# An expert layer's first units: weights of the shared expert brought forward, router steps rewritten and moved

## The chip, the cores and the metric

The kernel runs on one core of a Trainium2 chip. A core has five engines that run side by side, each through its own queue of instructions: TensorE (PE, matmuls), VectorE (DVE), ScalarE (ACT), GpSimd (POOL) and SyncE (SP, which here only issues transfers). They are held together by semaphores. The metric is the time of one execution on the device, in microseconds (us); lower is better.

## The reference: what is computed

Eight sequences of 64 tokens with 512 features (512 tokens, held as 4 tiles of 128) go through six residual blocks: attention over a context, 16-head self-attention, a layer of experts, attention over the same context with mask and gain, a wide self-attention, and three low-rank quantized blocks. The change lies in the experts, and at the end of the self-attention ahead of them:

```python
scores = softmax(xt @ gate_w.T)                       # 8 experts
top_vals, top_idx = lax.top_k(scores, 2)              # each token has two
for e in range(8): acc += c[:, e] * ((silu(xt @ w1[e] + b1[e]) * (xt @ w3[e] + b3[e])) @ w2[e] + b2[e])
z = (silu(xt @ sw1 + sb1) * (xt @ sw3 + sb3)) @ sw2 + sb2     # shared expert: all tokens
return acc + z
```

Here xt is the layer-normalised input. All weight matrices are 512x512 f32.

## The kernel before

Every f32 matrix is split into a rounded part ("hi", made by ACT with a Copy) and a rest ("lo", made by DVE or POOL with a subtraction), and each product is three matmuls, hi\*hi + lo\*hi + hi\*lo.

Stages follow each other, each in a block of its own that ends with all engines meeting: `att0` (`head_attention`), `ln2` (`layernorm`) and `moe` (`experts`). In `layernorm` DVE takes statistics, ACT a square root, DVE normalises four tiles (L118), PE transposes them (L144), ACT and DVE split them into `xT_hi` and `xT_lo` (L135, L124).

`experts` works in units of 128 tokens, 19 of them: 4 of the shared expert on all tokens (`SHARED`), 8 first ones, one for each routed expert (`NR`), and 7 more (`MORE`) for experts with more than 128 tokens. For a unit `u`, PE does `up(u)` (two products of 12 matmuls and one for the bias, into `ps_u`), `turn_hidden(u)` (transposes of the gated product `h`) and `down(u)` (12 matmuls and a bias, into `ps_y`). PE's order in its loop is: rows of unit u+1 turned (`turn_rows`, from unit 4 on), `down(u-1)`, `turn_hidden(u)`, `up(u+1)`. ACT makes `gated` (Silu) and `hT_hi`; DVE makes `h` (`hidden`) and `hT_lo` (`hidden_low`).

The tokens of routed units are gathered through DRAM: the router finds a slot for each token and choice (`slot_i`), POOL writes the 512 rows twice with 8 indirect transfers into `to_slots`, waits for them, and loads each unit's 128 rows into one of two buffers `xs`. So `turn_rows(4)` waits for the whole router, the 8 indirect transfers and a load.

The router on DVE: `choose` (maxima of the logits), `choose_two` (shares, and each expert's rank for a token by comparing all pairs), then PE counts with two matmuls how many tokens of a tile come before and in all (L1519, L1520), then `give_slots` on DVE. Every step of the router waits for the one before it.

Weights come in through 4 raw buffers in the order of the table `mats`, one 1 MB transfer each; load n waits until the matrix n-4 has been split (`w_ready`). Matrices 0 to 2 are the shared expert's, loaded by SP in `ln2`; ACT splits the first two ahead of the router's Exp, and DVE makes their rests around the logits. All orders are written out by hand.

Lines that matter: L1001 load, L1008 `high`, L1013 `low`, L1123 Exp, L1127 and L1380 biases, L1214 indirect transfers, L1176 loads of rows, L1263 `hidden`.

## Time and profile before

| | us |
|---|---|
| three runs: lowest, median, highest | 1716.18, 1717.49, 1719.4 |
| profiled execution: its time | 1714.58 |
| its span, first to last instruction | 1712.9 |
| PE busy in the span | 1586.9 (93%) |
| DVE, ACT, POOL busy | 958.6, 669.9, 290.8 |
| mean granted TensorE clock | 0.965 of full |

The span is what the rows can be added up in; the profiled execution's own time is 1.68 us more. Busy shares are averages over stages with different limits, so the stage of the change is read by itself below: it begins at 235.7 us, and PE meets the first routed unit's rows at 297.3 us.

### The profile page before, as it was taken

The page shows a single profiled execution, that of the slowest core. Times are in us where ns is not written, and L with a number is a line of the kernel's source. Part 1 is how long each engine was busy: PE and PEld are TensorE (multiplying, and loading weights), DVE is VectorE, ACT ScalarE, POOL GpSimd, SP SyncE. Part 2 cuts the span into 40 slices and gives each one's busy share as a digit, 9 for nine tenths or more (in the row PEclk, how much of TensorE's full clock was granted, in tenths as well). Part 3 has the DMA queues.
Part 4 walks back from the last instruction along what each step waited for, and adds up shares of the span by engine and source line. Part 5 has one row for each costly group of instructions (what it writes and reads, how often), then busy time and mean ns, then how long its engine had stood idle before and what let it go on. Part 6 is the DMA issues. An engine that isn't in the chain of part 4 may idle for free. (4 is left out here: it accounts for less than half of the span.)

```text
span 1712.9 us, 31322 instructions
## 1 busy us (share of the span) xinstructions
PE 1586.9 (93%) x13061; PEld 1242.4 (73%) x13061; DVE 958.6 (56%) x1747; ACT 669.9 (39%) x1004; POOL 290.8 (17%) x220
## 2 busy tenths in 40 slices
PE   6997867999979999999999999999996899997898
PEld 4454646888867878788787878878875787785565
DVE  3233565888645655464555546455565856344665
ACT  2223342677613525244352434435333313312553
POOL 0002212244310000000000000000002424314452
PEclk9998988999989999999999999999998999999899
DMA  9965034899730302112030211303003212212530
GB/s 351 369 239 183 24 129 159 294 366 375 265 96 20 98 1 78 40 49 69 20 98 1 78 40 40 78 18 92 15 2 124 99 66 72 99 38 76 171 117 25
DMA packets 92171, 195.83 MB, mean 114 GB/s; under 512 B 11496, under 2 KB 46952, under 8 KB 83711
## 3 DMA queue, kind: packets, MB, share of 16 engines
q1 hardware_dynamic: 88990, 183.68, 33.0%
q0 software_dynamic: 3040, 10.15, 1.5%
q8 instruction: 104, 1.70, 0.4%
q14 instruction: 37, 0.30, 0.1%
HBM read 182.61 MB, written 11.20 MB: 113 GB/s over the span
## 5 line engine op out<-in xcount | busy, mean ns | idle before, releaser
L1786 DVE CUSTOM_DVE_ANT_0 ahead_pr<-cross_ps_s,ahead_mask 128x400 f32<-128x400 f32 (+2 forms) x256 | 134.5, 570 | 76.8 <-PE cross_ps_s L1918 76.4
L1907 PE MATMUL cross_ps_r<-ahead_wv_hi,ahead_T_hi 128*128 128x512 f32 (+1 forms) x416 | 170.1, 409 | 2.5 <-PEq L71 2.5
L1898 PE MATMUL cross_ps_r<-ahead_T_hi,ahead_wk_hi 128*128 128x400 f32 (+1 forms) x480 | 171.6, 358 | 0.0
L1898 PE MATMUL cross_ps_r<-ahead_T_lo,ahead_wk_hi 128*128 128x400 f32 (+1 forms) x480 | 166.0, 346 | 0.0
L1898 PE MATMUL cross_ps_r<-ahead_T_hi,ahead_wk_lo 128*128 128x400 f32 (+1 forms) x480 | 165.6, 345 | 0.0
L1907 PE MATMUL cross_ps_r<-ahead_wv_hi,ahead_T_lo 128*128 128x512 f32 (+1 forms) x416 | 163.9, 394 | 0.0
L1907 PE MATMUL cross_ps_r<-ahead_wv_lo,ahead_T_hi 128*128 128x512 f32 (+1 forms) x416 | 163.8, 394 | 0.0
L1699 ACT ACTIVATE ahead_keys<-cross_ps_r,ahead_bk 128x400 f32<-128x400 f32 (+1 forms) x120 | 71.5, 595 | 215.7 <-PE cross_ps_r L1898 215.5
L1776 DVE TENSOR_TENSOR ahead_vals<-cross_ps_r,ahead_bv 128x512 f32<-128x512 f32 (+1 forms) x104 | 71.6, 689 | 143.7 <-PE cross_ps_r L1907 140.7
L1718 ACT ACTIVATE ahead_pT<-cross_ps_r 128x512 f32<-128x512 f32 (+1 forms) x184 | 88.5, 514 | 161.5 <-PE cross_ps_r L1930 160.9
L2471 POOL TENSOR_SCALAR ahead_mask<-ahead_mask 128x1601 f32<-128x1601 int32 x8 | 18.7, 2339 | 702.2 <-DMA ahead_mask<-in_mask 680.6
L1705 ACT ACTIVATE ahead_pr<-ahead_pr,ahead_nmax 128x1601 f32<-128x1601 f32 x64 | 103.9, 1626 | 72.0 <-DVE ahead_nmax L1793 72.0
L1802 DVE SCALAR_TENSOR_TENSOR ahead_pr<-ahead_pr,ahead_rinv,ahead_gn 128x1601 f32<-128x1601 f32 x64 | 127.4, 1990 | 2.8
L1930 PE MATMUL cross_ps_r<-all_ident,ahead_pr 128*128 128x128 f32 (+1 forms) x832 | 116.2, 277 | 5.2 <-ACT ahead_keys L1699 3.3
L1013 DVE TENSOR_TENSOR moe_w_lo<-moe_raw,moe_w_hi 128x2048 fp32r<-128x2048 f32 x48 | 110.1, 2296 | 16.9 <-ACT moe_w_hi L1008 16.9
L1930 PEld LDWEIGHTS cross_ps_r<-all_ident,ahead_pr 128*128 128x128 f32 (+1 forms) x832 | 94.3, 140 | 21.0 <-ACT ahead_keys L1699 5.0
L1898 PEld LDWEIGHTS cross_ps_r<-ahead_T_hi,ahead_wk_hi 128*128 128x128 f32 x480 | 90.3, 188 | 19.5 <-issue 13.1
L1907 PEld LDWEIGHTS cross_ps_r<-ahead_wv_hi,ahead_T_hi 128*128 128x128 f32 (+1 forms) x416 | 76.4, 184 | 30.7 <-issue 7.9
L1008 ACT ACTIVATE moe_w_hi<-moe_raw 128x2048 fp32r<-128x2048 f32 x48 | 91.5, 1913 | 4.6 <-DMA moe_raw<-in_w 4.6
L1907 PEld LDWEIGHTS cross_ps_r<-ahead_wv_hi,ahead_T_lo 128*128 128x128 f32 (+1 forms) x416 | 76.4, 184 | 19.9
L1898 PEld LDWEIGHTS cross_ps_r<-ahead_T_lo,ahead_wk_hi 128*128 128x128 f32 x480 | 90.2, 188 | 0.3
L1898 PEld LDWEIGHTS cross_ps_r<-ahead_T_hi,ahead_wk_lo 128*128 128x128 f32 x480 | 90.4, 188 | 0.0
(401 smaller groups left out, 3258.0 us busy)
## 6 DMA issues: line engine op xcount, KB each, us to landing
moe_raw<-in_w SPq DMA_DIRECT2D x48, 1024.0 KB, 6.7
ctx_raw_T<-in_ctxT SPq DMA_DIRECT2D x24, 1024.0 KB, 14.4
ahead_raw_T<-in_ctxT SPq DMA_DIRECT2D x43, 400.0 KB, 4.0
ctx_rows_first<-in_ctxN SPq DMA_DIRECT2D x8, 1024.0 KB, 9.6
att_raw_v<-in_a_wv SPq DMA_DIRECT2D x8, 1024.0 KB
att_raw_o<-in_a_wo SPq DMA_DIRECT2D x16, 512.0 KB, 4.5
ahead_raw_T<-in_ctxT SPq DMA_DIRECT2D x16, 402.0 KB, 6.5
ahead_mask<-in_mask SPq DMA_DIRECT2D x16, 400.2 KB, 5.3
```

The lines of the kernel that those rows point to most:

```text
L1008: act.activation(w_hi[i][w % 2][:, :, :], raw[n % RAW][:, :, :], ACT.Copy).then_inc(w_hi_ready, 1)
L1013: dve.tensor_tensor(w_lo[i][w % 2][:, :, :], raw[n % RAW][:, :, :], as_f32(w_hi[i][w % 2][:, :, :]), ALU.subtract).then_inc(w_ready, 1)
L1699: act.activation(keys_sb[:, a, chunk(c)], ps_r[:, bank_of["k", b, gg, c, a], 0:CHW[c]], ACT.Identity, bias=bk[:, 2 * gg + a:2 * gg + a + 1 ...
L1705: act.activation(pr[:, h, :], pr[:, h, :], ACT.Exp, bias=nmax[:, h:h + 1], accum_out=rsum[:, h:h + 1]).then_inc(exp_ready, 1)
L1718: act.activation(pT[0:JR[j0], n % SLOTS, u, 0:j1 - j0, :], ps_r[0:JR[j0], bank_of["t", b, gg, jg, u], 0:(j1 - j0) * P].rearrange("p (j q) ...
L1776: dve.tensor_tensor(vals_sb[0:r, j, :], ps_r[0:r, bank_of["v", b, j], :], bv[0:r, :], ALU.add).then_inc(v_ready, 1)
L1786: dve.tensor_tensor_reduce(pr[:, h, cols], ps_s[:, h, 0:CHV[c]], neg[:, cols], 1.0, LOW, ALU.add, ALU.max, cmax[:, h, c:c + 1]).then_inc(m ...
L1802: dve.scalar_tensor_tensor(out=pr[:, h, :], in0=pr[:, h, :], scalar=rinv[:, h:h + 1], in1=gn[:, :], op0=ALU.mult, op1=ALU.mult).then_inc(s ...
L1898: mm = pe.matmul(ps_r[:, at, 0:CHW[c]], w, t, start=(k == 0 and n == 0), stop=(k == KT - 1 and n == 2))
L1907: mm = pe.matmul(ps_r[0:r, at, :], t, w, start=(k == 0 and n == 0), stop=(k == KT - 1 and n == 2))
L1930: mm = pe.transpose(ps_r[0:JR[j], at, (j - j0) * P:(j - j0) * P + P], pr[:, u, j * P:j * P + JR[j]], ident[:, :])
L2471: pool.tensor_scalar(self.neg, self.mask[:, :], -1.0, 1.0e9, ALU.add, ALU.mult).then_inc(self.neg_ready, 1)
```

## The change

- The shared expert's three matrices are loaded in `att0` (after its weights have all been split), into raw buffers at a fixed address; in `ln2` SP loads only the small inputs and matrix 3. ACT splits matrix 0 ahead of the square root of `ln2` and matrix 1 behind it; POOL makes half of matrix 0's rest when the tiles are normalised; DVE makes the rest in halves in `moe`.
- The biases are split ahead of the Exp, except `b2`, which now lies in an `xs` buffer and comes last.
- `choose_two` compares all tiles in one instruction each; `part` (the two shares) is computed later.
- PE counts with one matmul and four that add into the same bank, ahead of `turn_hidden(0)`; `give_slots` becomes shorter, and stands ahead of `hidden_low(0)` and the third matrix's rest; what is not needed for `slot_i` is `give_owners`, behind `hidden_low(1)`.

```diff
 layernorm:  pool:
                 on_pool(pool)
+                if last_on_pool is not None:
+                    pool.wait_ge(xn_ready, NT)
+                    last_on_pool(pool)
             act:
+            if first_on_act is not None:
+                first_on_act(act)
             act.wait_ge(var_ready, 1)
 head_attention, sync:
                 load_qk(sp, 3)
+                sp.wait_ge(wqk_ready, NG)
+                sp.wait_ge(wv_ready, 1)
+                sp.wait_ge(wo_ready, OS)
+                sp.wait_ge(qk_done, 2 * NG)
+                load_after(sp)
 experts:
-            load(sp, 1)
-            load(sp, 2)
+            load(sp, 3)
...
+        def late_pool(pool):
+            pool.wait_ge(w_hi_ready, 1)
+            low_half(pool, 0, 0, UPPER).then_inc(first_low_ready, 1)
-        norm(prefetch, None, early_pool)
+        norm(prefetch, lambda act: high(act, 0, 1), early_pool, None, lambda act: high(act, 0, 0), late_pool)
 pool:
             pool.wait_ge(scattered, 16 * 2 * NT)
-            pool.wait_ge(spared, NR + MORE)
+            pool.wait_ge(bias_ready, 3)
 choose_two:
-                for t in range(NT):
-                    ...
+                other = pr[:, :, :].unsqueeze(2).to_broadcast([P, NT, NR, NR])
+                own = pr[:, :, :].unsqueeze(3).to_broadcast([P, NT, NR, NR])
+                dve.tensor_tensor(beats[:, :, :, :], other, own, ALU.is_gt)
...
 give_slots:
-                for t in range(NT):
-                    tt(counts[:, t + 1, :], counts[:, t, :], totals[:, t, :], ALU.add)
+                total = ps_places[:, NT, :]
+                dve.scalar_tensor_tensor(out=pos[:, :, :], in0=over_tokens(number[:, :]), scalar=float(P), in1=ps_places[:, 0:NT, :],
+                                         op0=ALU.mult, op1=ALU.add)
...
 dve:
+            low_half(dve, 0, 0, LOWER).then_inc(w_ready, 1)
+            low_half(dve, 0, 1, UPPER)
             dve.wait_ge(logits_done, 1)
...
             choose()
-            low(dve, 0, 1)
+            low_half(dve, 0, 1, LOWER).then_inc(w_ready, 1)
+            bias_low(0, ps_x[0:NE, :])
+            bias_low(1, ps_h[0:NE, :])
             choose_two()
             hidden(0)
+            give_slots()
             hidden_low(0)
+            bias_low(2, b2_sb)
             low(dve, 0, 2)
-            give_slots()
...
 pe, up:
+                    if u == 0 and i == 0:
+                        pe.wait_ge(first_low_ready, 1)
 pe, loop:
-                turn_hidden(u)
                 if u == 0:
...
+                    pe.matmul(ps_places, earlier[:, :], chosen[:, :, :], start=True, stop=False)
+                    for t in range(NT):
+                        count = pe.matmul(ps_places[:, t + 1:, :], ones[:, :], chosen[:, t:t + 1, :].to_broadcast([P, NT - t, NR]),
+                                          start=False, stop=(t == NT - 1))
+                turn_hidden(u)
```

ACT's queue from the start of `ln2` to the first Silu (`moe_w_hi` are the rounded parts, `moe_raw` the loaded matrices, `moe_pr` the Exp). Before:

```order
L130 ACT_TABLE_LOAD
L130 ACTIVATE ln_std<-ln_var 128x4
L135 ACTIVATE second_xT_hi<-ln_turned 128x4x128 x4
...
L1119 ACTIVATE moe_gate_hi<-moe_gate 128x32
L1008 ACTIVATE moe_w_hi_0<-moe_raw 128x2048 x2
L1123 ACT_TABLE_LOAD
L1123 ACTIVATE moe_pr<-moe_lg 128x32
L1127 ACTIVATE moe_bias<-moe_ps_x 9x512
L1127 ACTIVATE moe_bias<-moe_ps_h 9x512
```

and of the change:

```order
L1019 ACTIVATE moe_w_hi_0<-moe_raw_1166 128x2048
L135 ACT_TABLE_LOAD
L135 ACTIVATE ln_std<-ln_var 128x4
L1019 ACTIVATE moe_w_hi_0<-moe_raw_1167 128x2048
L140 ACTIVATE second_xT_hi<-ln_turned 128x4x128 x4
...
L1135 ACTIVATE moe_gate_hi<-moe_gate 128x32
L1019 ACTIVATE moe_w_hi_0<-moe_raw_1168 128x2048
L1139 ACTIVATE moe_bias<-moe_ps_x 9x512
L1140 ACTIVATE moe_bias<-moe_ps_h 9x512
L1142 ACT_TABLE_LOAD
L1142 ACTIVATE moe_pr<-moe_lg 128x32
```

Two splits have moved into `ln2`, the first ahead of a table load, and the Exp's table load has moved behind the biases.

DVE's queue from the hidden product of unit 0 (`moe_h`) on, where the router's end stands. Before:

```order
L1263 TENSOR_TENSOR moe_h<-moe_ps_u,moe_gated 128x512
L1272 TENSOR_TENSOR moe_hT_lo<-moe_ps_h,moe_hT_hi 128x512
L1013 TENSOR_TENSOR moe_w_lo_0<-moe_raw,moe_w_hi_0 128x2048
L1323 MEMSET moe_counts 128x8
L1252 TENSOR_TENSOR moe_counts<-moe_counts,moe_ps_g 128x8 x4
L1252 TENSOR_TENSOR moe_pos<-moe_ps_g,moe_counts 128x32
```

and of the change:

```order
L1279 TENSOR_TENSOR moe_h<-moe_ps_u,moe_gated 128x512
L1338 SCALAR_TENSOR_TENSOR moe_pos<-moe_number,moe_ps_g 128x32
L1342 TENSOR_SCALAR moe_over<-moe_ps_g 128x8 x3
...
L1355 TENSOR_REDUCE moe_slot_of<-moe_of_mine 128x8
L1356 CAST moe_slot_i<-moe_slot_of 128x8
L1288 TENSOR_TENSOR moe_hT_lo<-moe_ps_h,moe_hT_hi 128x512
L1379 TENSOR_TENSOR moe_bias<-moe_xs,moe_bias 9x512
L1028 TENSOR_TENSOR moe_w_lo_0<-moe_raw_1168,moe_w_hi_0 128x2048
```

The slots now come first, and the rest of `hT`, a bias and the third matrix's rest wait behind them.

PE's queue behind `up(0)` (`moe_ps_g` holds the counts). Before:

```order
L1451 MATMUL moe_ps_u<-moe_bias,moe_picks 128x512
L1472 MATMUL moe_ps_h<-all_ident,moe_h 128x128 x4
L1519 MATMUL moe_ps_g<-moe_chosen,moe_earlier 128x33
L1520 MATMUL moe_ps_g<-moe_chosen,moe_ones 128x33
L1466 MATMUL moe_ps_u<-moe_w_hi_0,second_xT_hi 128x512
```

and of the change:

```order
L1476 MATMUL moe_ps_u<-moe_bias,moe_picks 128x512
L1546 MATMUL moe_ps_g<-moe_chosen,moe_earlier 128x40
L1548 MATMUL moe_ps_g<-moe_chosen,moe_ones 128x32
...
L1548 MATMUL moe_ps_g<-moe_chosen,moe_ones 128x8
L1499 MATMUL moe_ps_h<-all_ident,moe_h 128x128 x4
```

The counts have moved ahead of the transposes of `h`.

## Rows read from the trace of the kernel before

**Rows 1.** Stretches: start:end, length, busy us of each engine, PE clock, DMA share, GB/s

```profile
235.70:297.30 61.60, 43.42 (x187) 32.73 (x187) 40.82 (x123) 23.39 (x26) 18.98 (x26) 0.87 0.55 199
320.00:440.00 120.00, 120.00 (x565) 97.33 (x564) 104.54 (x73) 88.81 (x84) 55.62 (x65) 1.00 0.94 356
```

**Rows 2.** Timeline of PE, 252 to 313: start, length, instruction, [idle before <-releaser]

```profile
255.95 0.50 PE L1451 MATMUL moe_ps_u<-moe_bias,moe_picks 128*128 128x512 f32 x1 [0.82 <-DVE moe_bias L1380]
...
259.05 0.39 PE L1451 MATMUL moe_ps_u<-moe_bias,moe_picks 128*128 128x512 f32 x1
...
263.44 0.93 PE L1472 MATMUL moe_ps_h<-all_ident,moe_h 128*128 128x128 f32 x4 [4.01 <-DVE moe_h L1263]
...
271.92 0.40 PE L1492 MATMUL moe_ps_y<-moe_w_hi,moe_hT_hi 128*128 128x512 f32 x1
...
276.29 0.66 PE L1472 MATMUL moe_ps_h<-all_ident,moe_h 128*128 128x128 f32 x4 [1.17 <-DVE moe_h L1263]
...
291.87 0.39 PE L1451 MATMUL moe_ps_u<-moe_bias,moe_picks 128*128 128x512 f32 x1
297.29 1.11 PE L1479 MATMUL moe_ps_x<-all_ident,moe_xs 128*128 128x128 f32 x4 [5.03 <-DMA moe_xs<-to_slots]
...
302.62 0.60 PE L1472 MATMUL moe_ps_h<-all_ident,moe_h 128*128 128x128 f32 x4
...
309.11 0.60 PE L1479 MATMUL moe_ps_x<-all_ident,moe_xs 128*128 128x128 f32 x4
...
312.57 0.60 PE L1472 MATMUL moe_ps_h<-all_ident,moe_h 128*128 128x128 f32 x4
```

**Rows 3.** Timeline of DVE, 252 to 274

```profile
252.90 2.28 DVE L1013 TENSOR_TENSOR moe_w_lo<-moe_raw,moe_w_hi 128x2048 fp32r<-128x2048 f32 x1
...
257.12 0.18 DVE L1299 TENSOR_REDUCE moe_rsum<-moe_pr 128x4 f32<-128x32 f32 x1
...
260.39 0.43 DVE L1252 TENSOR_TENSOR moe_beats<-moe_beats,moe_ties 128x256 f32<-128x256 f32 x1
...
262.70 0.69 DVE L1263 TENSOR_TENSOR moe_h<-moe_ps_u,moe_gated 128x512 f32<-128x512 f32 x1
...
267.87 0.07 DVE L1323 MEMSET moe_counts<- 128x8 f32 x1
...
273.76 0.17 DVE L1354 CAST moe_slot_i<-moe_slot_of 128x8 int32<-128x8 f32 x1
```

**Rows 4.** Timeline of POOL, 284 to 293, last indirect transfer and next load

```profile
284.02 2.67 POOL L1214 DMA_INDIRECT to_slots<-second_rows,moe_slot_i  x1 [0.30 <-issue]
292.49 1.19 POOL L1176 DMA_DIRECT2D moe_xs<-to_slots  x2 [5.79 <-DMA to_slots<-second_rows,moe_slot_i]
```

**Rows 5.** Timeline of ACT, 235 to 258

```profile
235.76 1.28 ACT L130 ACT_TABLE_LOAD   x1 [7.05 <-PEq L71]
238.78 0.20 ACT L130 ACTIVATE ln_std<-ln_var 128x4 f32<-128x4 f32 x1 [1.74 <-DVE ln_var L113]
...
256.54 1.28 ACT L1089 ACT_TABLE_LOAD   x1
257.83 0.60 ACT L1089 ACTIVATE moe_gated<-moe_ps_u 128x512 f32<-128x512 f32 x1
```

**Rows 6.** Timelines of DVE and POOL in `ln1`, and of DVE in `ln2`

```profile
144.31 3.95 DVE L118 TENSOR_SCALAR second_rows<-all_x,ln_mv,ln_rstd 128x512 f32<-128x512 f32 x4
145.56 2.42 POOL L497 TENSOR_TENSOR att_qk_lo<-att_raw_qk,att_qk_hi 128x1024 fp32r<-128x1024 f32 x1 [2.29 <-ACT att_qk_hi L493]
239.23 1.91 DVE L118 TENSOR_SCALAR second_rows<-all_x,ln_mv,ln_rstd 128x512 f32<-128x512 f32 x4
```

**Rows 7.** Last query and key matmul of `att0`; a matrix's split by ACT; weights' loads, median us to landing

```profile
209.73 0.40 PE L787 MATMUL att_ps_r<-second_xT_hi,att_qk_lo 128*128 128x512 f32 x1
246.06 1.89 ACT L1008 ACTIVATE moe_w_hi<-moe_raw 128x2048 fp32r<-128x2048 f32 x1
moe_raw<-in_w SPq DMA_DIRECT2D x9, 1024.0 KB, 4.9
```

More of the change, by code:

```diff
@@ L895, in _, with experts @@
                         project(g, 0)
-def experts(nc, stage, norm, x, rows, xT_hi, xT_lo, ident, to_slots, zeroed, before, gate, w1, w3, w2, b1, b3, b2, ahead):
+def experts(nc, stage, norm, x, rows, xT_hi, xT_lo, ident, to_slots, zeroed, raw, w_loaded, before, gate, w1, w3, w2, b1, b3, b2, ahead):
     NR = NE - 1
@@ L913, in experts @@
         results = nc.dram_tensor(f"{stage}_results", (1 + 2 * TOK + (NR + MORE) * P, D), F32).ap()
-        RAW, XS, PICKS = 4, 2, 8
-        raw = [m.sb(f"raw{i}", [P, KT, D]) for i in range(RAW)]
+        RAW, XS, PICKS = len(raw), 2, 8
+        m.sb("raw_room", [P, RAW, KT, D])
         w_hi, w_lo = [[None, None] for _ in range(3)], [[None, None] for _ in range(3)]
@@ L936, in experts @@
         beats, ties = m.sb("beats", [P, NT, NR, NR]), m.sb("ties", [P, NT, NR, NR])
[L937 to L939 removed]
+        rank, mine, of_mine = m.sb("rank", [P, NT, NR]), m.sb("mine", [P, 2, NT, NR]), m.sb("of_mine", [P, 2, NT, NR])
+        chosen = m.sb("chosen", [P, NT + 1, NR])
+        pos, slots = m.sb("pos", [P, NT, NR]), m.sb("slots", [P, NT, NR])
         over = m.sb("over", [P, 3, NR])
@@ L942, in experts @@
         place = m.sb("place", [P, 1])
-        shift = m.sb("shift", [P, NR])
+        shift, behind = m.sb("shift", [P, NR]), m.sb("behind", [P, NR])
         owner = m.sb("owner", [P, MORE])
@@ L1057, in _ @@
         def _(sp):
-            for n in range(3, len(mats)):
+            for n in range(RAW, len(mats)):
                 load(sp, n)
@@ L1084, in gate_up @@
             def gate_up(u):
-                if u == 0:
-                    act.wait_ge(bias_ready, 3)
                 act.wait_ge(up1_done, u + 1)
@@ L1311, in choose_two @@
-                dve.tensor_scalar(second[:, :, :], rank[:, :, :], 1.0, None, ALU.is_equal)
-                step(dve.tensor_scalar(chosen[:, 0:NT * NR], rank[:, :, :].rearrange("p t e -> p (t e)"), 2.0, None, ALU.is_lt))
-                dve.sem_inc(chosen_ready, 1)
-                for c, mine in enumerate((first, second)):
-                    tt(rank[:, :, :], pr[:, :, :], mine[:, :, :], ALU.mult)
-                    step(dve.tensor_reduce(part[:, c, :], rank[:, :, :], AX_X, ALU.add))
+                dve.tensor_scalar(chosen[:, 0:NT, :], rank[:, :, :], 2.0, None, ALU.is_lt).then_inc(chosen_ready, 1)
@@ L1318, in give_slots, with over_choices @@
+                for c in range(2):
+                    ranked = dve.tensor_scalar(mine[:, c, :, :], rank[:, :, :], float(c), None, ALU.is_equal)
+                step(ranked)
+            def over_choices(ap):
+                return ap.unsqueeze(1).to_broadcast([P, 2, NT, NR])
             def give_slots():
                 dve.wait_ge(counted, 1)
-                before_it = ps_g[:, 0:NT * NR].rearrange("p (t e) -> p t e", e=NR)
-                totals = ps_g[:, NC:NC + NT * NR].rearrange("p (t e) -> p t e", e=NR)
@@ L1328, in give_slots @@
                 for i in range(3):
-                    step(dve.tensor_scalar(over[:, i, :], counts[:, NT, :], float(P * (i + 1)), None, ALU.is_gt))
+                    more = dve.tensor_scalar(over[:, i, :], total, float(P * (i + 1)), None, ALU.is_gt)
+                step(more)
                 step(dve.tensor_reduce(tiles[:, :], over[:, :, :].rearrange("p i e -> p e i"), AX_X, ALU.add))
@@ L1333, in give_slots, with give_owners @@
                 step(dve.tensor_reduce(shift[:, :], upto, AX_X, ALU.add))
+                tt(tiles_to[:, :], shift[:, :], behind[:, :], ALU.add)
+                step(dve.scalar_tensor_tensor(out=slots[:, :, :], in0=ps_places[:, 0:NT, :], scalar=float(P), in1=over_tokens(tiles_to[:, :]),
+                                              op0=ALU.is_ge, op1=ALU.mult))
+                step(dve.scalar_tensor_tensor(out=slots[:, :, :], in0=slots[:, :, :], scalar=float(P), in1=pos[:, :, :],
+                                              op0=ALU.mult, op1=ALU.add))
+                tt(of_mine[:, :, :, :], over_choices(slots[:, :, :]), mine[:, :, :, :], ALU.mult)
+                step(dve.tensor_reduce(slot_of[:, :, :], of_mine[:, :, :, :], AX_X, ALU.add))
+                dve.tensor_copy(slot_i[:, :, :], slot_of[:, :, :]).then_inc(slots_ready, 1)
+            def give_owners():
                 tt(tiles_to[:, :], shift[:, :], tiles[:, :], ALU.add)
-                step(dve.tensor_reduce(number[:, :], before_sb[:, :, :], AX_X, ALU.add))
                 whose = beats[:, 1, 0:MORE, :]
@@ L1359, in give_slots, with bias_low @@
                 dve.tensor_tensor(pick[:, NR + 1:], picked[:, 0, :], picked[:, 1, :], ALU.add).then_inc(pick_ready, 1)
+                for n in range(NR + MORE):
+                    dve.tensor_scalar(spare[:, n:n + 1], place[:, :], float(1 + 2 * TOK + DH + n * P), None, ALU.add).then_inc(spared, 1)
+                tt(of_mine[:, :, :, :], over_choices(pr[:, :, :]), mine[:, :, :, :], ALU.mult)
+                step(dve.tensor_reduce(part[:, :, :], of_mine[:, :, :, :], AX_X, ALU.add))
+            def bias_low(i, of):
+                dve.wait_ge(bias_hi_ready, i + 1)
+                dve.tensor_tensor(bias[DH:DH + NE, i, :], of, as_f32(bias[0:NE, i, :]), ALU.subtract).then_inc(bias_ready, 1)
             dve.wait_ge(gate_hi_ready, 1)
@@ L1394, in _ @@
                 hidden_low(u)
+                if u == 1:
+                    give_owners()
                 if 1 <= u - 1 < SETS:
```

89 lines of the change are left out of this document (36 added, 53 removed).

## The prediction

> **What bounds the kernel now.** I read the table of stretches first, then the timelines of the engines over the stretch of the change. From 235.7 to 297.3 PE is busy 43.42 of 61.60 us, with a granted clock of 0.87; from 320 to 440 it is busy 120.00 of 120.00 at 1.00 [rows 1]. So the later units are PE's own work, and what the change can win lies ahead of 297.3. PE's timeline there shows four waits: 0.82 us for the first bias, 4.01 for `h` of unit 0, 1.17 for `h` of unit 1, 5.03 for the first gathered rows [rows 2]. They are not independent. The first three delay PE; the last ends when the chain router, indirect transfers, load ends, whatever PE did before. A gain in the first three alone would only lengthen the fourth, so both chains are worked out, and the later one counts.
>
> After two of the waits PE is slow too. The transposes and `down` ahead of unit 4 take 5.33 us (297.29 to 302.62), the same work one unit later 3.46 (309.11 to 312.57) [rows 2]. The difference of 1.87 is the half clock (1.2 GHz) after an idle time of over 5 us.
>
> **Stage `ln2`.** ACT now does a split of 1.89 us ahead of the table load: 235.76 + 1.89 + 1.28 = 238.93, where the square root started at 238.78 [rows 5, 7]. That costs **0.17** (with the handover), and all later times shift by it. The second split (239.1 to 241.0) is over when the first transposed tile comes, at 240.99 before. POOL's half of a rest (2.42 us for this size) would hurt beside the normalising: in `ln1` that took 3.95 us beside such an instruction, against 1.91 alone [rows 6]. Here POOL waits until the tiles are normalised (239.23 + 1.91 + 0.17 = 241.3), so it runs to 243.7, beside the `xT_lo` subtractions, and ends before the stage does. I take nothing; the bound is the difference of 2.04. The loads can't be late: the last query-key matmul is at 209.7, three loads of about 4.9 us follow, and ACT wants the first at 235.8 [rows 5, 7].
>
> One rule speaks against this step: the Trainium skill (ScalarE: Activation LUTs, What ACT_TABLE_LOAD costs) adds a drain of about 1.38 us to each switch of tables. The row shows a load of 1.28 us with the Silu 0.01 behind it [rows 5], so the trace does not agree; by the page the square root would come 1.4 us later and the whole sum would be smaller by that.
>
> **PE up to the first gathered rows.** `up(0)` starts 0.17 later. Its first bias is now ready: the Copy stands ahead of the Exp on ACT, and its rest on DVE ahead of `choose_two`. So the last matmul of `up(0)` is at 259.05 - 0.82 + 0.17 = 258.40, and ends at 258.8 [rows 2].
>
> DVE: the rest of the second matrix is halved here (1.14 us), with two biases behind it, not three. Before, 252.90 to 257.12 held 2.28 plus three biases, 0.65 each [rows 3]. Now 253.07 + 1.14 + 1.30 = 255.5 for the start of `choose_two`. Its Exp is ready: biases on ACT to 253.1, table load 1.28, Exp 0.23, 254.6. `choose_two` took 5.58 us (257.12 to 262.70). The 28 short steps of `give_slots` took 5.89 us (267.87 to 273.76), 0.21 each, and a step over 256 elements 0.43 [rows 3]. Now it is 3 short steps, 5 of 0.46 with the handover, and three small ones in 0.4: 3.3 us. So DVE is free for `h` at 258.8, PE has ended at 258.8, and with 0.1 of handover `h` is at 258.9, not 262.70.
>
> PE turned `h` 0.74 after its start (262.70, 263.44): now 259.65. The five counting matmuls lie in this gap of 0.8 us and are no longer behind the transposes. Transposes and `up` at full clock take 6.49 (302.62 to 309.11), so `down(0)` starts at 266.1, against 271.92 [rows 2, 3]. DVE must have the third matrix's rest by then: `give_slots` ends at 262.0 (below), then `hT_lo` 0.7, a bias 0.65, 2.28: 265.6. It holds by 0.5 us; missing it costs PE one for one.
>
> `down(0)` takes 3.46 less 0.35 for the transposes, 3.1: `turn_hidden(1)` at 269.2 and not 276.29, as `h` of unit 1 no longer stands behind `give_slots` and `spare`. That is 7.1 earlier, with nothing else waiting up to 291.87 + 0.23: **PE is at the gathered rows at 285.0**. `give_owners` (about 3.3 us, 271.0 to 274.3) lies on DVE between `hT_lo` of unit 1 and `h` of unit 2, which is due at 275.5: nothing.
>
> **The rows' chain.** `give_slots` starts at 259.5, when `h` and the counts are done. It is `pos` and three compares without waits between them (0.5), eight steps of 0.21 to 0.25 (1.85) and the cast (0.17): `slot_i` at 262.0, against 273.93. From there to PE's first transpose it took 297.29 - 273.93 = 23.36 us: eight indirect transfers, 5.79 for the last to land, then a load of 4.80 (292.49 to 297.29) [rows 2, 3, 4]. The last transfer was issued in 2.67 us, beside a 2.28 us subtraction on DVE; the others took 0.96 to 1.22. In the new order a subtraction of the same size (263.3 to 265.6) lies beside the second, so I keep 23.36: **rows at 285.4**. With the 1.7 us gone, or with fewer weight loads beside the landing, they would come at 282 to 284, and PE's 285.0 decides.
>
> The Trainium skill (SBUF — State Buffer, Who interferes with whom) says that a DVE tensor_tensor with two SBUF inputs takes only the shared read port, and infers that descriptor generation needs the write port. By it the 2.67 would not be the subtraction's doing, and the order of the two on the queues would not matter. The row of 2.67 does not agree.
>
> **The sum**, against the profiled execution's 1714.58 us (span 1712.9): the later chain moves the first gathered rows from 297.29 to 285.4, -11.9 us, the 0.17 of `ln2` within it; PE waits 0.4 there and not 5.03, so its clock stays up, -1.87. Together **-13.8: 1700.8**. The median of the three runs (1717.49) is 2.9 above the profiled execution, so on its scale **1703.7 us**. Changes of below 0.2% (3.4 us) can't be told from none.
>
> **Rivals.**
>
> *The rows come later than I take it.* POOL's eight transfers now run beside `give_owners`' small instructions, 15 of them tensor_scalar, the third matrix's rest and a bias. The row for it is the 2.67 of one transfer; against it, the first transfers before ran beside the 15 `spare` instructions in 1.22 or less. If two or three more transfers each lose 1.7 us, rows come at 289 to 290.5, PE waits 4 to 5 us as before, and the clock falls again: -7 to -8.5, 1709 to 1710.5 on the median's scale.
>
> *`ln2` gets longer.* The second split delays the tiles' rounding, or POOL beside DVE does, by up to the 2.04 of `ln1`. All behind it moves along: -11.8, 1705.7. By the page on table loads 1.4 longer, 1705.1, with the place and size nearly the same. The row of Silu speaks against the latter.
>
> *PE meets a new wait in the shared units.* The third rest is late by more than the 0.5 of margin, or DVE's `choose_two` runs a microsecond over. It costs 1 to 2 us on PE, and where the router is late, on the rows as well: 1705 to 1706.
>
> *No gain, or slower.* The time of the later units turns out not to be PE's alone. The 5 us at 297 gave loads and splits a start; DMA is at 0.94 with 356 GB/s from 320 on, ACT and DVE at 0.74 and 0.87 [rows 1]. If the raw buffers are not ahead when unit 4 begins 12 us sooner, PE waits in each of 15 units. It decides against the change from 13.8 / 15 = 0.9 us a unit; at 1.2 the time is 1721.7. Against it: load n waits for a split, not for the clock on the wall, so the loads move with PE; and loads 4 to 6 are now let go by 265.6, nearly 20 us ahead of their use.
>
> **How the numbers follow.** My case (rows or PE decide near 285) 0.62; later rows 0.15; longer `ln2` 0.10; a new wait in the shared units 0.09; later units pay 0.04, half of that slower. The first has its own range of 1702 to 1705.5. The range reaches down to 1701.5 (PE's chain decides, 0.6 less, and the runs of before spread by -1.3 and +1.9 about their median), and up to 1709.0, into the case of later rows. Faster by over 0.2%: 0.95; within it 0.03; slower 0.02.
>
> **What the profile of the changed kernel would show.** Right: the wait for `h` of unit 0 under 1.2 us, none for the bias and for `h` of unit 1; `slot_i` near 262; the first `turn_rows` near 285 with a wait under 2 us and full clock behind it; from there to the end the same time as before (1712.9 - 302.6 = 1410.3 after the transposes of `h` of unit 3). Wrong, if indirect transfers above 2 us stand in a row, if the square root of `ln2` starts after 239.2, if PE waits for `moe_w_lo` at `down(0)`, or if units from 4 on start more than 10 us apart (9.95 before, 302.62 to 312.57).

## The result, and the profile after

The changed kernel took 1700.97 us (median of 6 runs, 1697.27 to 1707.14), the kernel before on the same chip 1716.84 (6 runs, 1714.65 to 1719.98): a ratio of 0.9906, 95% interval 0.9886 to 0.9926, or 16.1 us less, from 12.7 to 19.6. It is faster. The forecast was 1703.7 with a range from 1701.5 to 1709.0, so the time lies 0.5 us below the range. The forecast difference of 13.8 us lies inside the measured interval; what was off is looked at below.

The profiled execution after took 1702.87 us, span 1701.1, mean granted clock 0.968 (before: 1714.58, 1712.9, 0.965). Its stretches, with the columns of [rows 1]: the stage of the change up to the gathered rows, and 120 us of later units.

```profile
235.70:285.50 49.80, 41.31 (x192) 32.04 (x193) 37.00 (x103) 23.52 (x26) 23.27 (x30) 0.90 0.47 163
310.00:430.00 120.00, 119.78 (x567) 97.41 (x566) 102.48 (x73) 89.54 (x85) 58.47 (x67) 1.00 0.94 355
```

The stretch is 49.8 us long where it was 61.6. PE was idle in 18.2 us of it before, and is idle in 8.5 now. PE's timeline at the places of [rows 2]:

```profile
258.93 0.39 PE L1476 MATMUL moe_ps_u<-moe_bias,moe_picks 128*128 128x512 f32 x1
259.19 0.41 PE L1546 MATMUL moe_ps_g<-moe_chosen,moe_earlier 128*128 128x40 f32 x2
259.43 1.04 PE L1548 MATMUL moe_ps_g<-moe_chosen,moe_ones 128*128 128x32 f32 x8
260.32 0.63 PE L1499 MATMUL moe_ps_h<-all_ident,moe_h 128*128 128x128 f32 x4
...
266.80 0.47 PE L1519 MATMUL moe_ps_y<-moe_w_hi,moe_hT_hi 128*128 128x512 f32 x1
...
269.87 0.60 PE L1499 MATMUL moe_ps_h<-all_ident,moe_h 128*128 128x128 f32 x4
...
285.35 0.39 PE L1476 MATMUL moe_ps_u<-moe_bias,moe_picks 128*128 128x512 f32 x1
285.58 0.60 PE L1506 MATMUL moe_ps_x<-all_ident,moe_xs 128*128 128x128 f32 x4
...
289.02 0.60 PE L1499 MATMUL moe_ps_h<-all_ident,moe_h 128*128 128x128 f32 x4
```

None of these rows has a wait ahead of it: the 0.82, 4.01, 1.17 and 5.03 us of [rows 2] are gone, and the transposes of the gathered rows follow the last bias of `up(3)` at once. From them to the transposes of `h` of unit 3 it is 3.44 us where it was 5.33. The granted clock was 1.00 in it (285.5 to 289.0); before, it was 0.50 from 297.2 to 301.0.

The router's end on DVE, as in [rows 3], and then POOL, as in [rows 4]:

```profile
259.46 0.69 DVE L1279 TENSOR_TENSOR moe_h<-moe_ps_u,moe_gated 128x512 f32<-128x512 f32 x1 [0.15 <-PE moe_ps_u L1476]
260.51 0.19 DVE L1338 SCALAR_TENSOR_TENSOR moe_pos<-moe_number,moe_ps_g 128x32 f32<-128x32 f32 x1 [0.35 <-PE moe_ps_g L1548]
...
262.85 0.17 DVE L1356 CAST moe_slot_i<-moe_slot_of 128x8 int32<-128x8 f32 x1
...
263.65 0.68 DVE L1379 TENSOR_TENSOR moe_bias<-moe_xs,moe_bias 9x512 fp32r<-9x512 f32 x1
264.36 2.29 DVE L1028 TENSOR_TENSOR moe_w_lo<-moe_raw,moe_w_hi 128x2048 fp32r<-128x2048 f32 x1
...
277.11 2.28 DVE L1028 TENSOR_TENSOR moe_w_lo<-moe_raw,moe_w_hi 128x2048 fp32r<-128x2048 f32 x1
```

```profile
263.94 1.48 POOL L1229 DMA_INDIRECT to_slots<-second_rows,moe_slot_i  x1 [10.46 <-DVE moe_slot_i L1356]
265.73 1.79 POOL L1229 DMA_INDIRECT to_slots<-second_rows,moe_slot_i  x1 [0.31 <-issue]
...
274.17 0.96 POOL L1229 DMA_INDIRECT to_slots<-second_rows,moe_slot_i  x1 [0.30 <-issue]
278.49 1.19 POOL L1191 DMA_DIRECT2D moe_xs<-to_slots  x2 [3.36 <-DMA to_slots<-second_rows,moe_slot_i]
281.83 0.31 POOL L1198 TENSOR_SCALAR moe_goes_f<-moe_xs,moe_spare 128x1 f32<-128x1 f32 x1 [2.15 <-DMA moe_xs<-to_slots]
```

The rows are in at 281.8, and PE wants them at 285.58: 3.8 us of slack. From `slot_i` (263.02) it took 18.8 us, not the 23.36 that the prediction kept. Of the 4.55 us between the two, the landing of the last transfer gave 2.43 (3.36 us after its issue and not 5.79 [rows 4]), the load behind it 1.46 (3.34 for 4.80), and the eight issues 0.65.

SP's timeline shows why this stretch can change. Before, the weight load that the fourth matrix's subtraction lets go began at 285.89, while the indirect transfers were still landing (until 292.49). After, it begins 0.9 us behind their landing:

```profile
285.89 0.33 SPq L1001 DMA_DIRECT2D moe_raw<-in_w  x1
```

```profile
279.42 0.33 SPq L1012 DMA_DIRECT2D moe_raw<-in_w  x1
```

(The first row is of the kernel before, the second of the changed one.) The start of `ln2` on ACT after, against [rows 5]:

```profile
236.31 1.91 ACT L1019 ACTIVATE moe_w_hi<-moe_raw 128x2048 fp32r<-128x2048 f32 x1 [6.88 <-PEq L71]
238.24 1.28 ACT L135 ACT_TABLE_LOAD   x1
239.53 0.20 ACT L135 ACTIVATE ln_std<-ln_var 128x4 f32<-128x4 f32 x1
```

The stage began 0.55 us later than before (236.31 against 235.76). In the profiles of this case the stage begins anywhere from 233.3 to 239.0, whatever the kernel. Times below are therefore also given from ACT's first instruction in `ln2`.

### The profile page after: what moved, and what is told of

It reads as the page before. It is cut to its first block and busy times, and to the rows that moved or that the text cites. A ratio compares the mean times of both kernels' runs of the same rounds, so it can differ in the third digit from the quotient of the medians.

```text
span 1701.1 us, 31322 instructions
## 1 busy us (share of the span) xinstructions
PE 1584.0 (93%) x13067; PEld 1241.8 (73%) x13067; DVE 954.3 (56%) x1728; ACT 670.4 (39%) x1004; POOL 297.1 (17%) x221
## 5 line engine op out<-in xcount | busy, mean ns | idle before, releaser
L1028 DVE TENSOR_TENSOR moe_w_lo<-moe_raw,moe_w_hi 128x2048 fp32r<-128x2048 f32 (+1 forms) x49 | 109.7, 2241 | 13.6 <-ACT moe_w_hi L1019 13.3
```

Source lines behind the costliest of these rows:

```text
L1028: return engine.tensor_tensor(w_lo[i][w % 2][:, ks, :], raw[n % RAW][:, ks, :], as_f32(w_hi[i][w % 2][:, ks, :]), ALU.subtract)
```

## The experiments

All times are medians; a ratio is to the kernel before on the same chip, and gains in us are worked out from the ratio.

**The two kernels again.** No edit.

> The changed kernel once more. The change gave -15.9 us where -13.8 were forecast; PE reaches the first gathered rows as forecast, but its units after that come every 9.88 us and not every 9.98. Theory A (the 0.1 us a unit belongs to a single execution, or to its chip, and not to the change): this profile may show any period from 9.85 to 10.0, and the ratio to before lies near 0.992 (-13.8 us), within 0.989 to 0.994. Theory B (the change makes the later units faster): 9.88 again, and before again 9.98, with a ratio near 0.9906.

> The kernel before once more, against itself. Ratio 1.000, and how far the interval reaches from it is what this measurement can tell. Theory A: the period of the later units in this profile lies anywhere from 9.85 to 10.0. Theory B: 9.98, as in the first profile of it. The shared units must look as before: waits of 0.8, 4.0, 1.2 and 5.0 us under both.

Changed: 1701.35 us, 0.9917 [0.9904, 0.9930], that is -14.2 us. Before: 1714.43, 1.0001 [0.9989, 1.0013]. So the gain is 14 to 16 us, and medians of the kernel before differ by up to 2.7 us between chips and hours (1714.16 to 1716.84). The profiles show what repeats and what does not. PE's units from 4 on come every 9.87 us again, and every 9.97 in the kernel before. But PE reached the rows 50.1 us after the start of `ln2`, not 49.3: the granted clock, at 0.50 in the router's first matmuls behind a wait of 3 us, came back at about 250 in the first profile (3 us after these matmuls began) and only at about 253 in this one (5.5 us after), and the transposes of `h` of unit 0 began 24.9 us after the start and not 24.0. The rows still came first, by 4.3 us. Their landing took 2.94 us:

```profile
279.29 1.19 POOL L1191 DMA_DIRECT2D moe_xs<-to_slots  x2 [2.94 <-DMA to_slots<-second_rows,moe_slot_i]
```

**One half alone, the weights.** The changed kernel's early loads and splits, with the router's end as before. Its old `choose_two` and `give_slots`, and the buffers that they use, are left out here:

```diff
             hidden(0)
-            give_slots()
             hidden_low(0)
             bias_low(2, b2_sb)
             low(dve, 0, 2)
+            give_slots()
...
+                turn_hidden(u)
                 if u == 0:
...
-                turn_hidden(u)
```

> The early weights, the bias order and the b2 buffer of the change, with the router's end of before: choose_two tile by tile, the old give_slots behind the third matrix's rest, counts behind the transposes. Two-chain theory: h of unit 0 at about 261.7, PE waits 2 to 2.5 us for it and 1.2 for h of unit 1, slot_i at about 273.5, so rows decide: with 23.4 us from slot_i to PE the rows come at 296.9 and the gain is about 1 us; with the 18.8 us seen in the changed kernel they come at 292.5, the wait is about 2.5 us, and the gain 5 to 7. Rival (each half brings its part of PE's waits): half of the whole, -7 or more, whatever the rows do.

1715.23 us, 1.0001 [0.9988, 1.0014]: nothing. `slot_i` was done at 272.91 and PE had the rows at 296.18, 23.3 us later, with a wait of 4.91. PE waited less at `h` of unit 0 (3.14 for 4.01) and not at all for a bias, but longer at `h` of unit 1 (1.74 for 1.17). What it saved was of no use: the chain of the rows decided, as the two chains of the prediction say.

```profile
296.18 1.11 PE L1506 MATMUL moe_ps_x<-all_ident,moe_xs 128*128 128x128 f32 x4 [4.91 <-DMA moe_xs<-to_slots]
```

**The other half alone, the router.** The kernel before, with the changed `choose_two`, counts and `give_slots` in their new places (only the moves are shown):

```diff
             hidden(0)
+            give_slots()
             hidden_low(0)
             low(dve, 0, 2)
-            give_slots()
...
-                turn_hidden(u)
                 if u == 0:
...
+                turn_hidden(u)
```

> The router's end of the change (merged choose_two, short give_slots ahead of hT_lo, counts ahead of the transposes, owners later), with weights loaded and split as before and biases in their old places. Two-chain theory: bias wait of 0.8 stays, h of unit 0 at about 261.0 with a wait of 1 to 1.5 us after the counts, none for h of unit 1, slot_i near 264.6, rows early enough (283 to 288), PE at the gathered rows near 287.5: -9 to -12 us, most of the whole. Rival (early weights are what counts, as the change's title says): -5 or less.

1703.87 us, 0.9943 [0.9922, 0.9965]; its profiled execution took 1702.1, less than the changed kernel's. It still waits for a bias (1.30) and for the counts (0.77), and not for the rows. PE is at the rows 51.0 us after the start of `ln2`, against 49.3 in the changed kernel and 61.5 before. So the router's end is worth about 10.5 of the 12.3 us. The weights have what is left, once the rows are no longer in the way: 1.8 us by this pair of profiles, 0.9 by the changed kernel's second profile (50.1). The times can't tell this half from the whole: the two intervals, 0.9922 to 0.9965 and 0.9904 to 0.9930, overlap.

**Slots late.** The changed kernel, with only the order on DVE put back:

```diff
             hidden(0)
-            give_slots()
             hidden_low(0)
             bias_low(2, b2_sb)
             low(dve, 0, 2)
+            give_slots()
```

> The changed kernel with one thing undone: the new short give_slots stands behind hT_lo, the last bias and the third matrix's rest again, 3.7 us later. The counts still come ahead of the transposes. Theory (18.8 us from slot_i to the rows, 3.7 us of slack in the changed kernel): rows just in time or up to 1 us late, PE waits under 1.5 us, +0 to +1.5 us. Rival (the forecast's 23.4 us from slot_i, so no slack): rows near 289.5, wait of 4 us, clock falls, +4 to +6 us.

1705.74 us, 0.9939 [0.9918, 0.9961]. `slot_i` came at 269.6 and the rows at 291.9, with a wait of 4.55; slot to rows took 22.4 us. A constant of 18.8, as expected for this run, would have put them at 288.4. The last issue began inside a subtraction and took 2.21 us, and the landing was long again, beside the load that this subtraction let go at 281.05:

```profile
278.74 2.28 DVE L1028 TENSOR_TENSOR moe_w_lo<-moe_raw,moe_w_hi 128x2048 fp32r<-128x2048 f32 x1
279.64 2.21 POOL L1229 DMA_INDIRECT to_slots<-second_rows,moe_slot_i  x1 [0.30 <-issue]
287.38 1.19 POOL L1191 DMA_DIRECT2D moe_xs<-to_slots  x2 [5.53 <-DMA to_slots<-second_rows,moe_slot_i]
```

**The rows' slack.** Five or fourteen dependent memsets on POOL ahead of the indirect transfers (into a buffer of rows that is overwritten later), in the changed kernel:

```diff
             pool.wait_ge(slots_ready, 1)
+            for i in range(5):       # 14 in the second
+                pool.memset(xs[:, 0, :], 0.0).then_inc(paused, 1)
+                pool.wait_ge(paused, i + 1)
```

> The changed kernel with 5 memsets of 0.55 us on POOL between the slots and the indirect transfers, about 3.2 us in all. Slack theory (rows land 3.7 us before PE wants them): no wait or under 0.5 us at the first gathered rows, time as the changed kernel's within noise. No-slack rival: +3 us.

> The same with 14 memsets, about 9 us. Slack theory: a wait of 9 - 3.7 = 5.3 us at the first gathered rows, and the half clock behind it (1.8 us): +7 us. No-slack rival: +9 and the clock, +11 us. If +7: the price of the clock is shown by the matmuls of down(2) at 0.43 us start to start in place of 0.23.

Five memsets took 2.9 us and put the first issue 2.5 us later: 1701.39 us, 0.9924 [0.9902, 0.9947], no wait, the time of the changed kernel. This says little on the slack, since the rows came no later: 45.6 us after the start of `ln2`, against 45.5. The issues had mostly moved out of the subtractions' way and took 0.9 us less, and the landing took 2.07 and not 3.36. Fourteen memsets took 8.3 us and put the first issue 7.8 us later: 1710.78, 0.9970 [0.9953, 0.9986]. PE waited 8.55 us. The rows came 12.7 us later than in the changed kernel, as two issues were stretched (3.04 and 2.35 us, 2.4 more in all) and the landing had again met a weight load (2.5 more); PE was ready 0.4 later; less the 3.75 of slack that makes the 8.55. The two landings:

```profile
277.70 1.19 POOL L1192 DMA_DIRECT2D moe_xs<-to_slots  x2 [2.07 <-DMA to_slots<-second_rows,moe_slot_i]
```

```profile
293.67 1.19 POOL L1192 DMA_DIRECT2D moe_xs<-to_slots  x2 [5.90 <-DMA to_slots<-second_rows,moe_slot_i]
```

**Biases turned first.** PE transposes the biases ahead of the gate's matmuls, to take work out of the path at 253:

```diff
+            pe.wait_ge(small_loaded, 16 * 5)
+            for i, ps in enumerate((ps_x, ps_h)):
+                ...
             pe.wait_ge(gate_ready, 1)
             for k in range(KT):
...
-            pe.wait_ge(small_loaded, 16 * 5)
-            for i, ps in enumerate((ps_x, ps_h)):
-                ...
```

> The changed kernel with PE's 8 transposes of the biases ahead of the gate matmuls: they need only the small inputs, and PE idles 3.1 us there until gate_lo is ready. Theory: 0.4 to 0.6 us of the transposes fall into the idle time, everything behind comes that much earlier: -0.5 us in the profile at the first gathered rows, too little for the ratio to tell. Rival: the logits come later, the router's chain with them, and h of unit 0 is waited for: 0 or +0.5.

1699.92 us, 0.9915 [0.9893, 0.9936], not told apart from the changed kernel (0.9906 and 0.9917). PE was at the rows 283.61 - 234.09 = 49.5 us after the start of `ln2`, against 49.3, so the half microsecond that was expected did not come. The wait for the logits grew from 0.48 to 0.86.

**The loads held back.** The kernel before, with the load behind the fourth matrix's subtraction (n = 7) waiting for the indirect transfers, and the next for the rows:

```diff
+            if n == 7:
+                sp.wait_ge(scattered, 16 * 2 * NT)
+            if n == 8:
+                sp.wait_ge(xs_loaded[1], 16)
             sp.dma_start(raw[n % RAW][:, :, :], weights[i][e]).then_inc(w_loaded[n % RAW], 16)
```

> The kernel before, with two weight loads held back on SP: the eighth matrix (issued at about 286) until the eight indirect transfers have landed, the ninth (at 291) until the first two loads of rows have. Theory (the way from slot_i to the rows takes 23 us where weight loads lie beside it and 18 to 19 where they don't): landing of the last indirect transfer 2 to 3 us after its issue in place of 5.8, load of rows 3.2 in place of 4.8, PE's wait for the rows 1 us or less, full clock behind it, -4 to -6 us, and no new wait for the held weights. Rival (the indirect transfers themselves need the 23 us, the changed kernel's 18.8 comes from something in the new router): wait of 5 us and time unchanged, or slower by the held loads.

1709.95 us, 0.9966 [0.9951, 0.9981], 5.8 us faster than before by two waits more. The last transfer still took 2.68 us to issue, so that was not what made the landing long. The load of rows behind it took 5.35 us (4.80 before), as the weight load held back went out at 288.02, beside it:

```profile
283.47 2.68 POOL L1218 DMA_INDIRECT to_slots<-second_rows,moe_slot_i  x1 [0.30 <-issue]
288.23 1.19 POOL L1180 DMA_DIRECT2D moe_xs<-to_slots  x2 [2.08 <-DMA to_slots<-second_rows,moe_slot_i]
```

PE waited 1.87 us for the rows, and the 3.53 us behind them (293.58 to 297.11) were at a granted clock of 1.00.

**Three counting matmuls more on PE**, in the kernel before:

```diff
+                    for _ in range(3):
+                        pe.matmul(ps_g[:, 0:NC], earlier[:, :], chosen[:, :], start=True, stop=True)
                     pe.matmul(ps_g[:, 0:NC], earlier[:, :], chosen[:, :], start=True, stop=True)
```

> The kernel before with the first counting matmul done four times over (3 more small matmuls on PE, as many as the changed kernel has more). Theory Q in the form that the place of PE's later instructions in their stream decides the 2.5 ns: 9.87 and -1 us, less 0.2 for the three. Theory P: 9.97 and the time of before.

1708.15 us, 0.9958 [0.9941, 0.9975]: 7.2 us faster, by more work on PE. This was a surprise. The trace gave a reason: PE was later by the added matmuls, so `h` of unit 2 and DVE's fourth subtraction came 10.37 us after `slot_i` and no longer 9.65. The last issue had then begun 0.29 us earlier, and took 0.96; before, it began 0.44 us after the subtraction. And the load that this subtraction lets go (285.08) had only 0.4 us of the landing beside it.

```profile
282.77 2.28 DVE L1013 TENSOR_TENSOR moe_w_lo<-moe_raw,moe_w_hi 128x2048 fp32r<-128x2048 f32 x1
282.48 0.96 POOL L1214 DMA_INDIRECT to_slots<-second_rows,moe_slot_i  x1 [0.30 <-issue]
285.52 1.19 POOL L1176 DMA_DIRECT2D moe_xs<-to_slots  x2 [2.08 <-DMA to_slots<-second_rows,moe_slot_i]
```

Since that was read and not tested, two more kernels were run.

**The same delay on DVE alone**, in the kernel before, ahead of the fourth subtraction:

```diff
             for u in range(1, UNITS):
                 hidden(u)
                 if SHARED <= u + 1 < UNITS:
                     slots_low(u + 1)
+                if u == 2:
+                    for _ in range(8):
+                        step(dve.memset(over[:, :, :], 0.0))
                 if 1 <= u - 1 < SETS:
                     low(dve, u - 1, 0)
```

> The kernel before, with eight small memsets on DVE (a step of about 0.11 us each, some 0.9 us together) ahead of its subtraction of matrix 3, behind h of unit 2; PE's work is untouched. What is open: why three extra counting matmuls on PE made the kernel 7 us faster. Theory (a meeting of three things): in the profile before, this subtraction began 9.65 us after slot_i, that is while the last indirect transfer was being issued (2.67 us), and load 7, let go at its end, ran beside the landing (5.79 us). The three matmuls put the subtraction to 10.37 us after slot_i, behind the last issue, and the load behind the landing. By it 0.9 us on DVE do the same: last issue below 1.1 us, landing 2.1 to 2.4 us, rows 18 to 20 us after slot_i, PE's wait for them under 2 us, 5 to 8 us faster than before. Rival (something on PE or in the counts was faster in that kernel): nothing of this here, the last issue 2.7 us, landing 5.6, PE's wait 5 us, the time of before, at most 0.9 us longer.

1711.49 us, 0.9968 [0.9950, 0.9985], 5.5 us faster, with nothing changed on PE. The memsets took 1.13 us; DVE and POOL:

```profile
285.25 1.13 DVE L1394 MEMSET moe_over<- 128x24 f32 x8
286.41 2.29 DVE L1013 TENSOR_TENSOR moe_w_lo<-moe_raw,moe_w_hi 128x2048 fp32r<-128x2048 f32 x1
```

```profile
285.66 0.96 POOL L1214 DMA_INDIRECT to_slots<-second_rows,moe_slot_i  x1 [0.30 <-issue]
288.70 1.19 POOL L1176 DMA_DIRECT2D moe_xs<-to_slots  x2 [2.08 <-DMA to_slots<-second_rows,moe_slot_i]
```

The subtraction began 0.2 us before the end of the last issue, which kept its 0.96. PE's wait for the rows was 0.49 us. The load went out at 288.73, with the landing done. So the theory of the meeting held, and the rival, that something on PE had become faster, fell.

**Slots late, loads held.** `slots_late` with the two waits of `before_hold`.

> The changed kernel with the slots late (slots_late, 4 us slower than the changed kernel), and load 7 held until the indirect transfers have landed, load 8 until the second unit's rows are in. Contention theory: the landing falls from 5.5 to about 2.1 us, the rows come 3.4 us or more earlier, PE's wait for them falls from 4.55 to about 1.2 us and the clock behind stays up: 1700 to 1703. If the late slots cost by themselves: 1705 to 1706, as in slots_late. If holding the loads starves the units behind: above 1706, with waits for matrices in the units from 4 on.

1703.50 us, 0.9925 [0.9898, 0.9952]. The landing was 2.06 us and PE's wait 1.88; the late slots mostly cost through the meeting of transfers. The ratio is between those of the changed kernel and of `slots_late` (0.9939); the intervals overlap, and only the rows of the profile tell them apart.

**The place of the buffers.** 128 bytes more in a partition ahead of the experts' later buffers, in either kernel:

```diff
+        m.sb("pad", [P, 32])
         over = m.sb("over", [P, 3, NR])
```

> The kernel before with 128 unused bytes per partition ahead of the small router tensors' end, so that the buffers behind them (xs, sT, gated, h, hT) lie where the changed kernel has them. In all profiles so far with the old router the later units come every 9.97 us (matmul start to start in down 0.2400), with the new one every 9.87 (0.2375). Theory P (place of the buffers): 9.87 here, -1.3 us. Rival Q (PE's stream of instructions, or anything else of the new router): 9.97.

> The changed kernel with the same 128 bytes put in: the buffers lie 256 bytes further than in the kernel before. Theory P (place, by its remainder to 256): 9.97 again. Theory Q: 9.87 as in the changed kernel. Otherwise as the changed kernel.

1713.24 us, 0.9984 [0.9967, 1.0000], and 1701.44, 0.9921 [0.9893, 0.9949]: the times alone can't tell. In the profiles it is plain. One group of `down`'s matmuls in each (groups with their shapes kept apart, from 320 to 420: count, busy us, mean ns), in the order before, changed, changed and padded, before and padded:

```profile
L1492 PE MATMUL moe_ps_y<-moe_w_hi,moe_hT_hi 128*128 128x512 f32 x40 | 16.7, 417 | 0.0
```

```profile
L1519 PE MATMUL moe_ps_y<-moe_w_hi,moe_hT_hi 128*128 128x512 f32 x40 | 16.6, 414 | 0.0
```

```profile
L1520 PE MATMUL moe_ps_y<-moe_w_hi,moe_hT_hi 128*128 128x512 f32 x40 | 16.7, 417 | 0.0
```

```profile
L1493 PE MATMUL moe_ps_y<-moe_w_hi,moe_hT_hi 128*128 128x512 f32 x40 | 16.5, 414 | 0.0
```

It is 417 ns at the place of before, in either kernel, and 414 at that of the changed one. `down` is not alone in it: its 13 matmuls and those of the first product of `up` each took 0.04 us less, the rest of the unit the remainder. A unit from 4 on, where nothing was waited for, took 9.97 us in the kernel before and 9.87 in the changed one; padded, before took 9.87 and the changed one 9.97. All the other kernels have the period of the kernel whose buffers' place they share: 9.97 for `before_hold`, `before_pe3`, `before_dve1` and `weights_only`, 9.87 for `router_only`, `slots_late`, `slots_late_hold`, `delay3`, `delay8` and `biases_first`.

## Why the prediction was right, and where it was wrong

Right, by its own steps:

- **Two chains, and the later one counts.** `weights_only` shows it best: PE's waits in front became shorter, and nothing came of it.
- **PE's chain.** Forecast from a start of `ln2` at 235.76: h(0) turned at 259.65, `down(0)` at 266.1, h(1) turned at 269.2, PE at the rows at 285.0. Measured, less the 0.55 us by which the stage began later: 259.77, 266.25, 269.32, 285.03. No step is off by more than 0.15. Part of this is luck. `up(0)` began 0.32 later than forecast, behind a wait of 0.48 for the logits that the sum doesn't have, and the gap at the bias, counted as 0.82, had cost PE nearer 1.16 with the slower start behind it (`up(0)` up to its last matmul took 6.96 us before, 5.80 after); the two cancel. And in the second profile, with the clock low for longer, PE was at the rows 50.1 us after the start of `ln2`, 0.9 later than forecast.
- **`slot_i`** forecast at 262.0, measured 263.02 - 0.55 = 262.5: 0.5 late. `choose_two` took the 3.3 us (256.12 to 259.46), and `give_slots` from `pos` to the cast the 2.5; between them the counts on PE came 0.5 later than 259.5. It had no effect, since the rows had slack. (In the second profile, 1.3 late.)
- **The clock** came back as forecast: 3.44 us behind the rows, not 5.33.
- **`ln2`.** The square root came 3.22 us after the start, where the row of before has 3.02; forecast 3.19. The two table loads ahead of it and ahead of Silu took 1.28 us, and the next instruction began 0.01 to 0.02 later. The rule weighed in the prediction (the Trainium skill, ScalarE: Activation LUTs, What ACT_TABLE_LOAD costs: a drain of about 1.38 us at each switch) would, as an estimate, have put the square root 1.4 later; the trace does not agree.
- **The third rest** was ready at 266.65 and `down(0)` began at 266.80: the margin was 0.15 us and not 0.5. The rival "PE meets a new wait" was that close.

Wrong:

- **The step of the mechanism that failed is "so I keep 23.36": the time from `slot_i` to the rows.** It measured 18.8. It isn't a constant: the landing took 2.06 to 2.15 us in six kernels without a weight load beside it, or for no more than its last 0.4 us (`delay3`, `router_only`, `before_hold`, `before_pe3`, `before_dve1`, `slots_late_hold`), and 5.37 to 5.90 where one went out 0.8 us before the end of the last issue (before, `weights_only`, `slots_late`, `delay8`). That the load is the cause, and not the long issue ahead of it, is shown by `before_hold` and `slots_late_hold`: they hold this load and the next, and the long issue stays (2.68 and 2.22 us). The changed kernel's own 3.36 lies between, and so do the 2.94 of its second profile and of the padded one, and the 2.96 of `biases_first`: no weight load was let go during these landings, and where the 0.8 to 1.3 us come from stays open. The prediction named the possibility ("with fewer weight loads beside the landing, they would come at 282 to 284, and PE's 285.0 decides") and took the other value. What should have decided was to be seen before: the fourth subtraction ended at 285.86, 11.9 us after `slot_i` and in the midst of the transfers of [rows 4]. In the new order it ended 16.4 us after `slot_i` (279.39), behind their landing. So PE decided, 0.4 us earlier than the sum has it: the step was 4.6 us off and cost the forecast 0.4, since the other chain came to nearly the same time. That it cost no more was luck.
- **The reason given for the 2.67 us issue** was half of it. One issue beside a subtraction did cost 1.7 us more. In the changed kernel the first two took 1.48 and 1.79, where without one they took 1.22 and 0.99: 1.1 us more together. The first began inside the bias's subtraction (263.65 to 264.33), the second inside the third rest's (264.36 to 266.65). But the larger part of the chain's stretch was the landing, which `before_hold` shortened by 3.7 us while its last issue still took 2.68.
- **A missing term, the buffers' place.** "From there to the end the same time as before" did not hold in the units: 15 of them took 302.62 to 452.11 = 149.49 us before and 289.02 to 437.88 = 148.86 after. 0.1 us a unit gives -1.5; small waits such as this one, new in the changed kernel, gave 0.9 back (in the second profiles of both it was 149.97 and 149.65):

```profile
395.32 0.66 PE L1506 MATMUL moe_ps_x<-all_ident,moe_xs 128*128 128x128 f32 x4 [0.21 <-DMA moe_xs<-to_slots]
```

- **The scale, the term of the sum that was mis-sized most.** 2.9 us were added since the median of three runs lay so far above the profiled execution. On the profile's scale the sum was 1700.8; the changed kernel's median is 1700.97, and its profiled execution lies 1.9 above its median, where that of the kernel before lies 2.3 below the median of its six runs. So the term for the changed kernel was -1.9 and not +2.9. Single runs of one kernel spread over 4 to 14 us, so this offset was chance, and a low end of 1701.5 left no room for it. On the profile's scale the account closes: 1700.8, less 0.4 and 0.6, plus the 0.55 by which the stage began later and the 2.4 behind the experts (below), makes 1702.8, and 1702.87 was measured. On the scale of the medians, 0.4 and 0.6 of the 2.7 us between 1703.7 and 1700.97 are the two steps above. The other 1.7, the largest part, is scatter of single executions that the offset took for a constant.

The two small terms make 13.8 + 0.4 + 0.6 = 14.8 us, between the two measurements of 16.1 and 14.2. In the profiled pair the stages behind the experts took 2.4 us longer, which no step explains and the medians do not show; that part stays open. It is of the size of the scatter: from the last of these units to the end it was 1259.2 to 1265.6 us over the 16 profiles.

Of the rivals, none came. What the later rows would have looked like is seen in `slots_late`: PE at the rows 54.7 us after the start of `ln2` (290.4 on the scale of [rows 2]), a wait of 4.55 and a granted clock of 0.50 for the next 2 us. It gained 10.5 us by the ratio, 6.7 to 14.1 by its interval, which holds the rival's price of 7 to 8.5:

```profile
291.93 1.11 PE L1506 MATMUL moe_ps_x<-all_ident,moe_xs 128*128 128x128 f32 x4 [4.55 <-DMA moe_xs<-to_slots]
```

## What to carry to other kernels

A duration that ends in "landed" is a price of the neighbourhood and not of the transfer: before it is kept in a sum, look on the other queue for what was beside it, and ask whether that will still be there in the new order. Where two chains end at one place, work out both and try each half of the change alone; the half that gains nothing by itself (here the weights, 0 us) may be worth something once the other is in (0.9 to 1.8 us of PE's time, by the profiles). And when a delay makes a kernel faster, look for two transfers that no longer meet.

## What the runs showed of the hardware

- Eight indirect transfers of 128 rows landed 2.1 us after the last issue in six kernels, 2.9 to 3.4 us in the changed kernel and its two nearest relatives, and 5.4 to 5.9 us beside a 1 MB weight load. An ordering that holds that load for some 2 us won 5.8 us of 1715 (`before_hold`), and 1.1 us of memsets on DVE won 5.5 (`before_dve1`).
- The load of rows behind them took 3.0 to 3.4 us where the nearest weight load went out 0.7 us or more behind it (the changed kernel, `delay3`, `router_only`) or long ahead of it (`delay8`), 4.5 to 5.2 where one went out 0.9 to 1.4 us ahead (before, `weights_only`, `slots_late`), and 5.0 to 5.7 where one went out within 0.5 us of it (`before_hold`, `before_pe3`, `before_dve1`, `slots_late_hold`).
- An indirect transfer's issue took 0.96 to 1.22 us. One that began while DVE subtracted two buffers of SBUF ended 0.83 to 0.87 us after that subtraction (0.83 before and in `slots_late`, 0.87 in the changed kernel), or 1.09 after it if it was the first of the eight (changed kernel, `router_only`, `delay3`): 1.34 to 3.04 us in all. One that had begun ahead of the subtraction kept its 0.96 or 0.97 (`before_pe3`, `before_dve1`, the seventh of `slots_late`). The size of the subtraction did not matter for this, only its end: the bias's of 9x512 did it too. The rule that the prediction weighed (the Trainium skill, SBUF — State Buffer, Who interferes with whom) infers that such a subtraction leaves the issue alone; these rows do not agree.
- Moving buffers by 128 bytes in each partition changed the matmuls of a unit by some 2.5 ns each (in `down` 0.2400 to 0.2375 us from start to start), and a unit of 39 by 0.10 us; a second 128 bytes changed it back. Which of the buffers it is was not tried.
- Behind a wait of 4.6 to 5.0 us the granted clock was 0.50, from the first microsecond on or from the second (`before_again`: 0.79, then 0.50), and the work of 3.46 us at full clock took 4.84 to 6.16 (`slots_late`, `before_again`, before, `weights_only`, `before_pad`). So the 1.87 us that the clock cost before is one value of 1.4 to 2.7. Behind a wait of 1.9 us (`before_hold`) it stayed at 1.00.
